# Fifty-five products of zeros in a two-layer kernel on eight cores

## The chip, the cores and the metric

The kernel runs on all eight NeuronCores of one Trainium2 chip. Each core takes one sequence of 512 tokens of width 256 and runs the same program on it; the cores exchange nothing. The time is that of the slowest core, in microseconds of the device, and lower is better.

## The reference

Four blocks follow each other, each with a residual and a layer norm (x is 8 x 512 x 256):

```python
x = _layernorm(x + attn0(x))     # q*cumsum(k*v)*denom, then Wo;  q,k,v = x@Wq.T, x@Wk.T, x@Wv.T
x = _layernorm(x + ffn0(x))      # 704 hidden: down(silu(gate(x)) * up(x)), integer weights with scales
x = _layernorm(x + attn1(x))     # layer norm, Mamba-2 of 8 heads beside a gelu MLP of 1024, plus residual
x = _layernorm(x + ffn1(x))      # 704 hidden, ternary weights with scales
```

What the change touches lies in attn0 and ffn0 and at the start of ffn1.

## The kernel before, in words

The program is written by hand for the five engines. The dictionary `STEPS` holds for each engine the list of its steps in the order in which it executes them; a name such as ("up0", 0, 3) is a step, here the fourth pair of column tiles of ffn0's up projection for the first half of the tokens (256 of 512). Each engine runs its list from the top; semaphores hold a step back until its inputs are there.

TensorE's list begins with attn0. Twenty products of a tile of zeros, `warm`, come first (line 665). Then for half 0 follow k, v and q, each 12 products of 128x256 in f16 (line 427: the weights and the tokens are split into a high and a low part, and three of the four cross products are summed), and out, 8 products in f32 with Wo (line 478). For half 1 follow k, v, q; then "tr" 0, four transposes of the normed tokens of half 0 (line 486); then out of half 1. Now comes ffn0: up0 in six steps for half 0, of 12 products each but the last. Between the fourth and the fifth stands ("restsum", 0), line 673, which sums the remainders of the integer weights over the partitions. DVE compares the sum with zero (line 1157, `exact`), and ("branch", 0) makes TensorE's program jump by this to one of two copies of the steps up to ("join", 0), one with and one without the low parts of the weights. The same is done for ffn1 with ("restsum", 1), ("branch", 1).

DVE's steps around the change: "split" makes the low part of the tokens (line 910, `early<-early`) that k needs; "v" multiplies k and v (line 929), "cum" sums over the tokens (line 939), "vh" multiplies by q (line 945) and releases out; "lo" makes the low parts of the weights (line 918), which v0, q0 and the up0 steps wait for; "tr" makes the low part tl (line 910) of the turned tokens, which up0 waits for. ScalarE makes the high parts (lines 710, 712), copies k (749), normalises (799), makes th (754) and sums the remainders (line 740, steps "rest"); restsum waits for the last of these.

Outputs of TensorE go to eight banks in turn, in the order of the list `ORDER`. A step asks for its bank with `fill`, which waits until the step eight places earlier has been read, and `ready` adds to the bank's semaphore with the last product. `BANK_USE` is made of the steps that are in `FILLS`; "warm" is not in it, so steps of that name leave the banks and counts of the others as they are.

Of the kernel before, what the change touches and what calls it, by code (L numbers as in the profile page):

```python
# [91 lines left out]
def piece_with(n, k, c0):  # L92
    for i, (ks, cs) in enumerate(pieces(n)):
# [7 lines left out]

STEPS = {
# [10 lines left out]
        ("turned", 2), ("fc2", 1), ("turned", 3), ("tq", 0), ("restsum", 1), ("wout", 1), ("branch", 1),  # L113
# [3 lines left out]
    ],  # L117
    "act": [
# [1245 lines left out]
```

## Time and profile before

| | us |
|---|---|
| median of 3 runs | 144.02 |
| lowest and highest run | 143.11 and 144.28 |
| span of the profiled execution (slowest core) | 141.1 |
| spans of the eight cores | 139.5 to 141.1 |
| TensorE busy of the span, on the slowest core | 120.2 (85%) |
| DVE, ScalarE, GpSimd busy | 100.9, 92.6, 57.5 |

The span runs from the first to the last instruction of a core. The profiled execution's own device time is not recorded apart from its span; 2.9 us lie between its span and the median of the runs, and where a time is derived below, span plus 2.9 stands for it. Times in the rows are microseconds from the start of the core's span. A TensorE row holds the start of the first product, the time to the modelled end of the last, the line, and the count; a group's end includes some time in which the next product already runs. "PEclk" is the granted clock of TensorE: 1.00 is 2.4 GHz and 0.50 is 1.2 GHz.

### The profile page before, as it was taken

What the parts mean: (1) busy time and instruction counts of PE and PEld (TensorE: products, weight loads), DVE (VectorE), ACT (ScalarE), POOL (GpSimd) and SP (SyncE); (2) the same over time, 40 slices, a digit from 0 to 9 for tenths busy, and PEclk for the clock granted to TensorE, in tenths of its full rate; (3) what the DMA queues carried; (4) which work ended last, traced back from release to release, by engine and by line L of the source; (5) the groups of instructions that cost most, each with busy time, mean ns of one, the idle gap of its engine ahead of it and who ended that gap; (6) DMA issues with size and microseconds to landing.
All of it is one profiled execution on the core that took longest, in us unless ns stands there. A gap on an engine that the chain in (4) does not pass through costs nothing.

```text
span 141.1 us, 2534 instructions; the slowest of 8 cores (139.5 to 141.1 us)
## 1 busy us (share of the span) xinstructions
PE 120.2 (85%) x876; PEld 93.3 (66%) x876; DVE 100.9 (72%) x217; ACT 92.6 (66%) x166; POOL 57.5 (41%) x108
## 2 busy tenths in 40 slices
PE   6595958987995599999999999999999999699610
PEld 4384836877784377847578545579899988588400
DVE  0359668939889665969969769799965037499960
ACT  3444687897769559956996989663915502967341
POOL 7200120077168338720299424100067603357681
PEclk9999996899999999999999999999999999999996
DMA  4999999991000000000297000000000000000022
GB/s 110 199 311 325 314 331 216 298 315 52 0 7 0 5 5 2 0 0 0 78 331 225 2 0 0 7 0 0 0 5 0 0 0 5 0 2 0 0 84 74
DMA packets 3983, 11.65 MB, mean 83 GB/s; under 512 B 512, under 2 KB 2048, under 8 KB 3584
## 3 DMA queue, kind: packets, MB, share of 16 engines
q1 hardware_dynamic: 3968, 11.44, 26.7%
q8 instruction: 10, 0.16, 0.4%
q14 instruction: 5, 0.04, 0.1%
HBM read 10.92 MB, written 0.52 MB: 81 GB/s over the span
## 4 chain that ended last, share of the span: by engine, by line
PE 62%; ACT 9%; DMA 7%; DVE 7%; POOL 4%; issue 4%; SPq 4%; POOLq 0%; DVEq 0%
PE bank L427 37%; DMA stage_a<-in_up0b 7%; PE bank L478 7%; PE bank L605 5%; PE bank L596 3%; PE bank L615 2%; PE bank L623 2%; PE bank L587 2%; DVE hsl L910 1%; ACT xn L793 1%; SPq L369 1%; ACT ffn_w L710 1%; PE bank L644 1%; POOL rs_ffn L1207 1%; ACT hat L799 1%
## 5 line engine op out<-in xcount | busy, mean ns | idle before, releaser
L1221 POOL TENSOR_TENSOR hl<-h,hh 128x256 f16<-128x256 f32 x20 | 16.3, 823 | 12.1 <-ACT hh L784 12.1
L768 ACT ACTIVATE sg<-bank,cols 128x256 f32<-128x256 f32 x20 | 9.3, 470 | 7.5 <-PE bank L427 7.4
L427 PE MATMUL bank<-th,ffn_w 128*128 128x256 f16 x60 | 12.3, 284 | 1.7 <-issue 1.3
L999 DVE SCALAR_TENSOR_TENSOR h<-bank,cols,sg 128x256 f32<-128x256 f32 (+1 forms) x24 | 11.1, 478 | 3.6 <-ACT sg L768 3.5
L1295 POOL TENSOR_TENSOR yy<-yy,zs 128x512 f32<-128x512 f32 x4 | 5.4, 1344 | 15.2 <-DVE yy L1133 15.2
L427 PE MATMUL bank<-tl,ffn_w 128*128 128x256 f16 x44 | 10.9, 279 | 0.0
L427 PE MATMUL bank<-fc_hi,ffn_w 128*128 128x256 f16 x64 | 10.8, 272 | 0.0
L427 PE MATMUL bank<-th,up_hi 128*128 128x256 f16 x44 | 9.9, 273 | 0.2 <-DVE tl L910 0.2
L427 PE MATMUL bank<-tl,up_hi 128*128 128x256 f16 x44 | 9.9, 273 | 0.0
L427 PE MATMUL bank<-early,attn_w 128*128 128x256 f16 x72 | 8.2, 273 | 1.7 <-DVE early L910 1.7
L1203 POOL TENSOR_SCALAR ve_attn<-mv_attn 128x2 f32<-128x2 f32 x2 | 0.5, 234 | 22.4 <-DVE mv_attn L958 22.4
L1087 DVE TENSOR_TENSOR_SCAN decay<-bank,entries 128x512 f32<-128x512 f32 x8 | 9.3, 1206 | 0.0
L784 ACT CAST hh<-h 128x256 f16<-128x256 f32 x20 | 7.7, 400 | 2.0 <-DVE h L999 1.9
L427 PEld LDWEIGHTS bank<-early,attn_w 128*128 128x128 f16 x72 | 7.0, 98 | 3.1 <-DVE early L910 2.2
L427 PE MATMUL bank<-fc_lo,ffn_w 128*128 128x256 f16 x32 | 8.7, 272 | 0.0
L605 PEld LDWEIGHTS bank<-early,decay 128*128 128x128 f32 x64 | 7.6, 192 | 1.0 <-issue 0.8
L427 PEld LDWEIGHTS bank<-th,ffn_w 128*128 128x128 f16 x60 | 6.1, 102 | 3.0 <-issue 2.0
L867 ACT ACTIVATE early<-bank,cols 128x512 f32<-128x512 f32 x8 | 5.5, 684 | 3.9 <-PE bank L427 2.6
L605 PE MATMUL bank<-early,decay 128*128 128x64 f32 x64 | 7.7, 273 | 0.0
L478 PE MATMUL bank<-wo,early 128*128 128x256 f32 x16 | 5.0, 463 | 3.1 <-DVE early L945 3.1
L478 PE MATMUL bank<-wout,attn_w 128*128 128x256 f32 x32 | 7.3, 381 | 0.0
L910 DVE TENSOR_TENSOR tl<-bank,th 128x512 f16<-128x512 f32 x4 | 2.8, 690 | 5.7 <-ACT th L754 5.7
(209 smaller groups left out, 372.1 us busy)
## 6 DMA issues: line engine op xcount, KB each, us to landing
stage_c<-in_dn SPq DMA_DIRECT2D x2, 768.0 KB, 10.9
stage_a<-in_up SPq DMA_DIRECT2D x1, 1408.0 KB, 7.7
stage_b<-in_fc SPq DMA_DIRECT2D x1, 1024.0 KB, 18.6
stage_a<-in_fc SPq DMA_DIRECT2D x1, 1024.0 KB, 7.7
stage_a<-in_up0b SPq DMA_DIRECT2D x1, 896.0 KB, 10.2
decay<-in_wssm SPq DMA_DIRECT2D x1, 776.0 KB, 14.1
early<-in_xt SPq DMA_DIRECT2D x2, 256.0 KB, 5.4
stage_a<-in_up0a SPq DMA_DIRECT2D x1, 512.0 KB, 7.0
```

What stands on the lines that cost most here:

```text
L427: op = mm(dst, left, right, start=first and n == 0, stop=last and n == len(pairs) - 1, skip_group_check=True)
L478: last = mm(dst[:, j * D:(j + 1) * D], act32[:, k, tile_tokens(i)], direct[w][:, k, :], start=k == 0 and j == 0, stop=k == nk - 1, skip_gr ...
L596: ready(mm(dst[:], bc32[part, 0, tile_tokens(c)], bc32[part, 1:, tile_tokens(c)], start=True, stop=True), name)
L605: last = mm(dst[:, h * HD:(h + 1) * HD], E[:, c, h, :], xdt[:, c % 2, h, :], start=True, stop=True)
L768: nc.scalar.activation(sg[:, q % 3, :], src[:, 0:HT], ACT.Silu, scale=scale[:, 2 * p:2 * p + 1]).then_inc(f["sg"], 1)
L784: nc.scalar.copy(hh[:, p, tokens(h)], h32[:, q % 3, :]).then_inc(f["hh"], 1)
L867: nc.scalar.activation(gl32[:, t % 2, :], src[:], ACT.Gelu_apprx_tanh, bias=col["fc1b"][:, t:t + 1], scale=1 / WS).then_inc(gl_done, 1)
L910: return v.tensor_tensor(out_, src, high, ALU.subtract)
L999: v.scalar_tensor_tensor(out=h32[p0:P, q % 3, :], in0=src[p0:P, c0:c0 + HT], scalar=scale[p0:P, t:t + 1], in1=sg[p0:P, q % 3, :], op0=ALU. ...
L1087: v.tensor_tensor_scan(E[:, c, g * GH:(g + 1) * GH, :].rearrange("p h t -> p (h t)"), src[:], entries[:], 0.0, ALU.mult, ALU.add).then_inc ...
L1221: g.tensor_tensor(hl[:, p, tokens(h)], h32[:, q % 3, :], hh[:, p, tokens(h)], ALU.subtract).then_inc(f["hl"], 1)
L1295: g.tensor_tensor(yy[:, c, :], yy[:, c, :], zs[:, c, :], ALU.mult).then_inc(yg_done, 1)
```

## The change

No order of any engine's steps changes. Seven steps ("warm", name, n) are put into TensorE's list, with 8 + 3 + 12 + 12 + 12 + 5 + 3 = 55 products in all. Each multiplies the tile of zeros by itself, n times, with 128 rows and 256 columns in f16, into the bank of the step that it is named after; the step itself starts its bank anew. The function that does it is there already and was not called:

```python
            def keep_warm(name, n):

                dst = fill(name)
                for _ in range(n):
                    mm(dst[:, 0:HT], warm[:, 0:P], warm[:], start=True, stop=True)
```

The lists, TensorE alone, where they differ:

```diff
-        ("k", 0), ("v", 0), ("q", 0), ("out", 0), ("k", 1), ("v", 1), ("q", 1), ("tr", 0), ("out", 1), ("up0", 0, 0),
-        ("up0", 0, 1), ("up0", 0, 2), ("up0", 0, 3), ("restsum", 0), ("branch", 0), ("up0", 0, 4), ("up0", 0, 5),
...
+        ("warm", "k0", 8), ("k", 0), ("warm", "v0", 3), ("v", 0), ("q", 0), ("out", 0), ("k", 1), ("v", 1),
+        ("warm", "q1", 12), ("q", 1), ("warm", "tr0", 12), ("tr", 0), ("out", 1), ("up0", 0, 0), ("up0", 0, 1),
+        ("warm", "up0_0_2", 12), ("up0", 0, 2), ("up0", 0, 3), ("restsum", 0), ("warm", "up0_0_4", 5), ("branch", 0),
...
-        ("up1", 0, 0), ("up1", 0, 1), ("up1", 0, 2), ("up1", 0, 3), ("tq", 1), ("up1", 0, 4), ("up1", 0, 5),
...
+        ("branch", 1), ("up1", 0, 0), ("up1", 0, 1), ("up1", 0, 2), ("up1", 0, 3), ("tq", 1), ("up1", 0, 4),
+        ("warm", "up1_0_5", 3), ("up1", 0, 5), ("up1", 1, 0), ("up1", 1, 1), ("up1", 1, 2), ("down1", 0),
```

## Rows read from the trace of the kernel before

**Rows 1.** Cores: span and mean granted clock of each.

```profile
core 0: 141.1 us, clock 0.979
core 1: 141.1 us, clock 0.976
core 2: 140.8 us, clock 0.985
...
core 6: 139.5 us, clock 0.986
```

**Rows 2.** Stretches of TensorE, cores 0, 6, 1: length, busy, PEclk, DMA share, GB/s.

```profile
23.00:24.00 1.00, 1.00 (x4) 0.50 1.04 164
...
23.00:24.00 1.00, 1.00 (x9) 1.00 0.97 141
...
33.00:34.00 1.00, 1.00 (x7) 0.50 0.13 53
```

**Rows 3.** Timeline of TensorE, the restsum of cores 0, 1, 2, 6: start, length, work.

```profile
30.49 0.73 PE L673 MATMUL bank<-rest,allone 128*128 128x1 f32 x6
...
29.37 0.80 PE L673 MATMUL bank<-rest,allone 128*128 128x1 f32 x6 [0.72 <-ACT decay L740]
...
30.26 0.80 PE L673 MATMUL bank<-rest,allone 128*128 128x1 f32 x6 [0.55 <-ACT decay L740]
...
28.79 0.73 PE L673 MATMUL bank<-rest,allone 128*128 128x1 f32 x6
```

**Rows 4.** Timeline of TensorE on core 0, 1 to 33 us.

```profile
1.11 4.45 PE L665 MATMUL bank<-warm 128*128 128x256 f16 x20 [1.11 <-DVE warm L903]
7.23 4.10 PE L427 MATMUL bank<-early,attn_w 128*128 128x256 f16 x36 [1.67 <-DVE early L910]
13.00 1.97 PE L478 MATMUL bank<-wo,early 128*128 128x256 f32 x8 [1.67 <-DVE early L945]
14.80 4.09 PE L427 MATMUL bank<-early,attn_w 128*128 128x256 f16 x36
19.73 0.63 PE L486 MATMUL bank<-ident,xa 128*128 128x128 f32 x4 [0.83 <-ACT xa L799]
21.77 2.98 PE L478 MATMUL bank<-wo,early 128*128 128x256 f32 x8 [1.41 <-DVE early L945]
...
32.56 0.27 PE L427 MATMUL bank<-th,ffn_w 128*128 128x256 f16 x1 [1.34 <-issue]
```

**Rows 5.** Timeline of DVE on core 0, 10 to 32 us.

```profile
10.06 0.69 DVE L929 TENSOR_TENSOR early<-early,bank 128x512 f32<-128x512 f32 x1 [0.90 <-PE bank L427]
...
20.93 0.69 DVE L945 SCALAR_TENSOR_TENSOR early<-bank,early 128x512 f32<-128x512 f32 x1
...
22.74 0.68 DVE L910 TENSOR_TENSOR tl<-bank,th 128x512 f16<-128x512 f32 x1
...
31.25 0.15 DVE L1157 TENSOR_SCALAR exact<-bank 1x1 int32<-1x1 f32 x1 [2.19 <-PE bank L673]
```

**Rows 6.** Timeline of TensorE on core 6, 21 to 24 us.

```profile
21.75 1.97 PE L478 MATMUL bank<-wo,early 128*128 128x256 f32 x8 [1.37 <-DVE early L945]
23.55 0.27 PE L427 MATMUL bank<-th,ffn_w 128*128 128x256 f16 x1
```

**Rows 7.** Timeline of ScalarE on core 0: the remainders of dn0.

```profile
28.44 1.47 ACT L740 ACTIVATE decay<-ffn_w 128x1536 f16<-128x1536 f16 x1
```

**Rows 8.** Timeline of TensorE, core 1 from v0, core 2 from k0.

```profile
9.00 2.78 PE L427 MATMUL bank<-early,attn_w 128*128 128x256 f16 x24 [1.31 <-DVE attn_w L918]
...
7.57 5.49 PE L427 MATMUL bank<-early,attn_w 128*128 128x256 f16 x36 [2.01 <-DVE early L910]
14.72 1.53 PE L478 MATMUL bank<-wo,early 128*128 128x256 f32 x6 [1.67 <-DVE early L945]
```

**Rows 9.** Timeline of TensorE on core 0, the last product of up1_0_5 and the next.

```profile
122.80 0.27 PE L427 MATMUL bank<-tl,up_hi 128*128 128x256 f16 x1
123.25 0.27 PE L427 MATMUL bank<-th,up_hi 128*128 128x256 f16 x1 [0.18 <-DVE tl L910]
```

More of the change, by code:

```diff
@@ L103 @@
     "pe": [
[9 rows of a table removed]
-        ("turned", 2), ("fc2", 1), ("turned", 3), ("tq", 0), ("restsum", 1), ("wout", 1), ("branch", 1),
[3 rows of a table removed]
[14 rows of a table added]
     ],
```

18 rows, old and new, of the table STEPS are left out of this document.

## The prediction

> **What bounds the kernel now.** I began with the spans of the eight cores, because the time is that of the slowest and the cores run the same program. The profiled execution spans 141.1 us on core 0; core 6 needs 139.5 [rows 1]. So 1.6 us separate cores that do identical work, and the first question is where. The granted clock by microsecond answers half of it: core 0 has a granted clock of 0.50 at 23 to 24 us, that is 1.2 GHz instead of 2.4, where core 6 has 1.00 [rows 2]. The second view is TensorE's timeline: the reader should find in it the start of ("restsum", 0), line 673, which ends the first part of the program, because the branch on exact weights hangs on it. It starts at 30.49 on core 0 and 28.79 on core 6, at 30.26 on core 2 [rows 3]. Subtract these from the spans: 141.1 - 30.49 = 110.6, 139.5 - 28.79 = 110.7, 140.8 - 30.26 = 110.5. In seven of the eight cores, these three among them, the difference lies between 110.5 and 110.8. Everything behind that point is therefore as rigid as one block: **a core's span is the start of restsum plus 110.6**, and a microsecond won or lost ahead of it is a microsecond of the end. Core 1 is the exception, 141.1 - 29.37 = 111.7: a second fall of the clock, to 0.50 at 33 to 34 us [rows 2], costs it 1.1 more behind the branch.
>
> What sets the start of restsum? On core 0 TensorE itself. Before the fall it did little: q1's last product is issued at 14.80 + 36 x 0.109 = 18.73, then stand only four transposes (19.73, 0.63 us) until out1 starts at 21.77, released by DVE's vh1, which runs 20.93 to 21.62 [rows 4, 5]. Then the eight f32 products of out1 take 2.98 us against 1.97 for the same eight of out0 [rows 4], and the first products of up0 are slow too. From there on core 6 shows the undisturbed pace: up0 from 23.55 to restsum at 28.79, 48 products, 5.24 us, **0.109 us each without a pause** [rows 3, 6]. Both cores start out1 together (21.77 and 21.75), so the low clock costs core 0 30.49 - 28.79 = 1.70 us. ScalarE's last input to restsum, the check of dn0's remainders, starts at 28.44 on core 0 and takes 1.47 with a short read behind it [rows 7]; it ends near 30.0, just before TensorE arrives.
>
> **The change, part by part.** Each zero product has the shape of the 128x256 f16 products above: 0.109 us at full clock, and at the low one 4.45 / 20 = 0.22 as in the warm-up [rows 4]. None of the seven blocks waits for anything new: it asks for a bank that the next named step asks for anyway, and the last users of these banks (none for the first four; out0 for up0_0_2; q1 for up0_0_4; the check for up1_0_5) are finished by then. No DMA, no DVE, ScalarE or GpSimd instruction is added; what queues behind a block is TensorE's own stream. In that stream there is no way round, so each block is either under an idle gap or it is a cost in full.
>
> Eight before k0: the warm-up ends at 5.56 and k0 starts at 7.23, waiting for DVE [rows 4]. 8 x 0.109 = 0.87, or 8 x 0.22 = 1.76 at the low clock, against a gap of 1.67: cost 0 to 0.09, taken as 0.
>
> Three before v0: k0, v0 and q0 run without a pause on core 0 and DVE's product of k and v is waiting for v0 (0.90 idle) [rows 5], so 3 x 0.109 = 0.33 goes on the path to out0: 13.00 becomes 13.33. Where v0 has to wait for its weights, as on core 1 (1.31 idle [rows 8]), it costs nothing. Ends 0 and 0.33; I take 0.33 for core 0.
>
> Twelve before q1, twelve before tr0: 1.31 us each. From 13.33: out0 1.80 (start to start, 13.00 to 14.80 [rows 4]) gives 15.13; k1 and v1, 24 products, 17.75; block 19.06; q1 20.37; block 21.68; four transposes, 0.63 less 0.17 of pipeline end (4.09 - 36 x 0.109), 22.14. So q1 is finished 0.4 us before vh1 wants it at 20.93, and out1 starts at 22.14 instead of 21.77: 0.37 us too late, of which 0.33 are the three products of v0. The idle that lowered the clock is gone; if the clock holds, out1 takes 1.80 and up0_0_0 can start at 23.94. It also needs tl, 22.74 to 23.42 before [rows 5]; with the transposes 22.14 + 0.17 and ScalarE's copy ahead of it I have it at 23.6, so TensorE stays the bound.
>
> Twelve before up0_0_2: here the traces show no gap at all; the 48 products of core 6 are back to back. So 1.31 us are a cost, unless DVE's weights come later than TensorE. The lower end is ScalarE: with up0_0_1 done near 26.6 its dn0 check starts about 28.05 and ends at 29.7, so without this block restsum would start at 29.7 at the earliest; **the block costs 0.8 to 1.31**. Sum for core 0: 23.94 + 24 x 0.109 = 26.56, block 27.87, 24 more 30.49. Restsum at **30.49, the same as before**: what the clock gives back (1.70) the blocks take (0.37 + 1.31).
>
> Here a rule of the Trainium skill gives another sum. Core 6 shows 0.109 us per pair of weight load and product [rows 3, 6]. The page "TensorE: Matmul & The Clock Gate", section "Back-to-back issue gap", gives 81 ns per pair at 128 columns and 131 at 512 in a sustained stream; between them that is, as an estimate, 98 ns at 256. By it the 39 products on this path would cost 0.4 us less. The measured rate decides, and the sum above goes by it.
>
> Five before the branch: restsum ends 31.22 and up0_0_4 starts 32.56, with DVE's check at 31.25 to 31.40 and the rest the branch's own time [rows 4, 5]. 5 x 0.109 = 0.55 lies in these 1.34 us: 0, or 0.36 if the branch waited for them (31.77 against 31.40). I take 0. It, and the denser stream ahead, leave less idle before core 1's second fall.
>
> Three before up1_0_5: its last product starts at 122.80, the next step at 123.25 when tl has come [rows 9]. 122.91 + 3 x 0.109 = 123.24: it fills the gap to 0.01 us. Cost 0 to 0.1, taken as 0.
>
> **The other cores.** Core 6 does all this without a lost clock to win back: out1 starts with core 0's, so restsum moves from 28.79 to 30.2 (v0's block hidden) or 30.5, its span from 139.5 to 140.8 to 141.2. Core 1 goes to about 30.6 and 141.2 if its second fall disappears. Core 2 is the awkward one: its 36 first products start at 7.57 and take 5.49 us instead of 4.10 [rows 4, 8], the low clock again, after a gap that the eight products now close. With k0 to out0 as on core 0 (5.77) plus 0.33 it starts out0 at 13.67 instead of 14.72, and restsum, 30.49 - 13.33 = 17.16 later, at 30.83: span 141.4. So the cores draw together at 140.8 to 141.4, instead of 139.5 to 141.1. **Slowest core 141.3.** Between the span and the median of the three runs lie 144.02 - 141.1 = 2.9 us, which nothing here touches: 144.2 us, 0.1% more. What one measurement can tell from no change is about 1% (its three runs spread from 143.11 to 144.28).
>
> **The rivals.** *The blocks are hidden.* If up0_0_2 has to wait anyway (weights or bank), restsum comes at ScalarE's 29.7 on every core: 29.7 + 110.6 + 2.9 = 143.2. For it: the clock's fall is certainly what separates the cores. Against it: core 6's unbroken 48 products. To be faster by over 1% (below 142.6) all eight cores would have to start restsum before 29.1, which core 6 and one other do now without any block.
>
> *The blocks land on a core that is late already.* If the low clock of core 2 at its start stays in spite of the eight products, out0 starts at 14.72, and where four blocks are in series behind it nothing can be caught up any more: now it recovers from 14.72 to a restsum at 30.26, 15.5 later, thereafter 17.2 later, 31.9. Span 142.5, time 145.4; up to 145.7 with v0's block too. It decides from an out0 later than about 14. For it: one core or two in eight show the slow start; against it: TensorE will have no pause from 1.11 to about 7.
>
> *The change doesn't do what it says*: products of zeros don't hold the clock. Then core 0 keeps its 1.70 loss and pays the blocks as well: 32.2, span 142.8, 145.7. Against it: 20 products of zeros are all that ran before k0, and k0, v0 and q0 then took 4.10 us for 36, full clock [rows 4].
>
> **How the numbers follow.** Forecast 0.60 (own range 143.6 to 144.8), hidden blocks 0.15, late core 0.17, no hold 0.08. Faster by over 1%: 0.07, the better half of the hidden case. Slower by over 1% (above 145.5): half of the late core and most of the last, 0.14. Within 1%: 0.79. The range reaches from the hidden case to the late core: 143.0 to 145.6.
>
> **What would show it.** Right: a granted clock of 1.00 from 7 us to the end of the products on all cores; restsum between 30.2 and 30.9 on all eight, spans within 0.7 us of each other; out1's eight products in 1.97; out1 released by TensorE's own order and no longer by vh1; no idle ahead of up0_0_2's block. Wrong: an idle gap between the block and up0_0_2, or a restsum released by ScalarE at 29.7 (hidden); out0 after 14 on some core (late); 0.50 anywhere in 20 to 36 us (no hold). What would upset all of it is a block behind 110.6 that turns out on the path.

## The result and the profile after

The changed kernel is slower: 147.69 and 147.87 us against a median of 143.93 (143.11 to 144.28) for the kernel before, a ratio of 1.027 (95% interval 1.021 to 1.034). Two further executions took 161 us, with two and four cores at a mean granted clock of 0.86 to 0.87; executions in which the cores of one half of the chip lag like this, or that lie over 1.5% above the fastest of their kernel, are left out of this ratio and of those below (in e9, the last, two of eight), but not of the medians below. The forecast was 144.2, with 143.0 to 145.6 as its range; the time lies above it.

The profiled execution spans 146.1 us on its slowest core, with 110 instructions more (2644 against 2534), which are 55 weight loads and 55 products. First the spans and clocks of the cores, which answer to [rows 1]:

```profile
core 0: 146.1 us, clock 0.963
core 1: 144.7 us, clock 0.973
core 2: 145.4 us, clock 0.962
...
core 6: 144.9 us, clock 0.983
```

The cores lie within 1.4 us of each other, all of them 3.6 to 6.0 us above their former spans. TensorE's timeline on core 0 (start, length, engine, line, work, and in brackets the idle time ahead with what ended it) answers to [rows 4], with the join behind it:

```profile
1.11 4.45 PE L666 MATMUL bank<-warm 128*128 128x256 f16 x20 [1.11 <-DVE warm L904]
5.35 1.09 PE L495 MATMUL bank<-warm 128*128 128x256 f16 x8
7.44 1.49 PE L428 MATMUL bank<-early,attn_w 128*128 128x256 f16 x12 [1.00 <-DVE early L911]
8.77 0.49 PE L495 MATMUL bank<-warm 128*128 128x256 f16 x3
...
13.54 1.97 PE L479 MATMUL bank<-wo,early 128*128 128x256 f32 x8 [1.67 <-DVE early L946]
...
20.58 1.47 PE L495 MATMUL bank<-warm 128*128 128x256 f16 x12
21.89 0.60 PE L487 MATMUL bank<-ident,xa 128*128 128x128 f32 x4
22.46 1.97 PE L479 MATMUL bank<-wo,early 128*128 128x256 f32 x8
...
26.88 1.47 PE L495 MATMUL bank<-warm 128*128 128x256 f16 x12
28.19 0.27 PE L428 MATMUL bank<-th,ffn_w 128*128 128x256 f16 x1
...
30.81 0.73 PE L674 MATMUL bank<-rest,allone 128*128 128x1 f32 x6
31.40 0.71 PE L495 MATMUL bank<-warm 128*128 128x256 f16 x5
33.03 0.27 PE L428 MATMUL bank<-th,ffn_w 128*128 128x256 f16 x1 [0.92 <-issue]
...
47.83 0.28 PE L428 MATMUL bank<-ffn_w,hh 128*128 128x256 f16 x1 [0.99 <-POOL hl L1222]
...
51.64 0.38 PE L428 MATMUL bank<-wssm_hi,hsh 128*128 128x264 f16 x1 [2.98 <-issue]
```

Down to the branch it reads as the prediction has it: out1's eight products take 1.97 us instead of 2.98, nothing stands idle ahead of up0_0_2's block, and restsum starts at 30.81 (30.49 in [rows 3]). The last line is the news. It is the first product of ("small", 0), right behind ("join", 0), where TensorE leaves the copy of the steps that it has run and jumps over the other copy. Before, the same product waited 0.62 us, for DVE:

```profile
48.81 0.29 PE L427 MATMUL bank<-wssm_hi,hsh 128*128 128x264 f16 x1 [0.62 <-DVE hsl L910]
```

Now it waits 2.98 us, and "issue" says that no semaphore, none of the kernel's own DMA transfers and no other engine ended this wait. All eight cores have it, between 2.62 and 3.08 us. To see what it costs, cut each span at the start of restsum and at this product (microseconds, worked out from the rows of each core; means of eight cores, and the lowest and highest):

| | restsum starts | restsum to join | join to end |
|---|---|---|---|
| before | 29.72 (28.79 to 30.53) | 18.51 (18.31 to 19.48) | 92.27 (92.16 to 92.42) |
| after | 30.71 (30.41 to 30.96) | 20.49 (20.19 to 20.83) | 94.27 (93.60 to 94.83) |

On core 0 the three parts give the whole difference: 30.81 + 20.83 + 94.46 = 146.1 against 30.49 + 18.32 + 92.29 = 141.1, that is 0.3, 2.5 and 2.2 us. (The times differ by 3.9 us and the two profiled spans by 5.0, because the profiled execution of the kernel before was 1.1 us quicker than that kernel's median; the section on the prediction comes back to this.) The third part is the clock. Stretches of TensorE behind the join (length, busy share and instructions of TensorE, its weight loads, DVE, ScalarE and GpSimd; then the granted clock, the DMA share and GB/s): core 0 before the change, then core 0 and core 6 after it:

```profile
49.00:50.00 1.00, 1.00 (x11) 0.87 (x10) 0.97 (x2) 0.31 (x1) 0.00 (x0) 1.00 0.00 0
...
51.00:52.00 1.00, 0.36 (x2) 0.29 (x3) 0.71 (x5) 0.00 (x0) 0.16 (x1) 0.50 0.00 0
52.00:53.00 1.00, 1.00 (x7) 0.69 (x5) 0.00 (x0) 0.00 (x0) 0.92 (x3) 0.50 0.06 16
...
56.00:57.00 1.00, 1.00 (x6) 0.49 (x5) 0.00 (x0) 0.07 (x1) 0.60 (x4) 0.67 0.00 0
57.00:58.00 1.00, 1.00 (x12) 0.90 (x10) 0.20 (x2) 0.76 (x4) 0.00 (x0) 1.00 0.00 0
...
51.00:52.00 1.00, 0.70 (x4) 0.54 (x5) 0.73 (x5) 0.00 (x0) 0.14 (x1) 0.68 0.08 16
52.00:53.00 1.00, 1.00 (x7) 0.66 (x6) 0.00 (x0) 0.21 (x1) 0.92 (x3) 0.50 0.00 0
53.00:54.00 1.00, 1.00 (x6) 0.72 (x5) 0.17 (x1) 0.17 (x1) 0.75 (x4) 0.50 0.03 8
54.00:55.00 1.00, 1.00 (x5) 0.33 (x4) 0.34 (x2) 0.38 (x1) 0.84 (x4) 0.61 0.00 0
55.00:56.00 1.00, 1.00 (x8) 0.61 (x7) 0.00 (x0) 0.18 (x1) 0.92 (x3) 1.00 0.00 0
```

Behind the wait the granted clock is 0.50, 1.2 GHz, on all eight cores; before, it was 1.00 there. Where it is low from 51.36 to 54.78 (core 6), the part behind the join is 1.35 us longer than its usual 92.25; where it is low from the first product at 51.64 to 56.66 (core 0), 2.2. So the loss has one origin, the wait at the join, and two parts: about 2.1 us of the wait itself (20.49 against some 18.4), and about 2.0 us of low clock that follows.

### The profile page after: what moved, and what is told of

Read it like the earlier page. It is cut to its first block, busy times and chain, and to the rows that moved or that the text cites. A ratio compares the mean times of both kernels' runs of the same rounds, so it can differ in the third digit from the quotient of the medians.

```text
span 146.1 us, 2644 instructions; the slowest of 8 cores (144.7 to 146.1 us)
## 1 busy us (share of the span) xinstructions
PE 126.5 (87%) x931; PEld 98.7 (68%) x931; DVE 101.2 (69%) x217; ACT 92.6 (63%) x166; POOL 57.7 (39%) x108
## 4 chain that ended last, share of the span: by engine, by line
PE 73%; ACT 6%; DVE 6%; issue 5%; POOL 4%; DMA 3%; SPq 0%; POOLq 0%; DVEq 0%
PE bank L428 44%; PE bank L479 8%; PE bank L606 5%; PE bank L495 4%; DMA early<-in_xt 3%; PE bank L597 3%; PE bank L588 2%; PE bank L616 2%; PE bank L624 2%; PE bank L487 1%; PE bank L645 1%; POOL rs_ffn L1208 1%; ACT hat L800 1%; ACT hh L785 1%; DVE early L940 1%
## 5 line engine op out<-in xcount | busy, mean ns | idle before, releaser
L428 PE MATMUL bank<-th,ffn_w 128*128 128x256 f16 x60 | 11.8, 273 | 1.3 <-issue 0.9
L1280 POOL TENSOR_TENSOR early<-early,decs 128x512 f32<-128x512 f32 x3 | 3.1, 1043 | 10.4 <-PE bank L624 6.6
L495 PE MATMUL bank<-warm 128*128 128x256 f16 x55 | 7.2, 273 | 0.0
```

The lines of the kernel that those rows point to most:

```text
L428: op = mm(dst, left, right, start=first and n == 0, stop=last and n == len(pairs) - 1, skip_group_check=True)
L495: mm(dst[:, 0:HT], warm[:, 0:P], warm[:], start=True, stop=True)
```

## The experiments

**The theory.** Nothing that was added runs between restsum and the join except five products, so what changed there may be the code's place. TensorE's program is one list of instructions, a weight load and a product for each pair, and it holds both copies. Counted in the compiled program, the jump at the end of the copy that runs (the weights are exact) stood at instruction 583 and its target, the join, at 916; in the changed kernel 52 zero products ahead of it move these to 687 and 1020. If the instructions reach the engine in blocks, fetched ahead in sequence, then a jump whose target is in the next block finds it there, and one that passes over a whole block doesn't. The page's list of DMA queues has a row for such fetches, here of the changed kernel, packets, MB and share:

```profile
q8 instruction: 10, 0.16, 0.5%
```

That is 16 KB each. The rival: the zero products that are executed disturb something behind them, the clock or the banks, and the place of the code has no part in it.

The Trainium skill has this rule on its page "Runtime: NRT & Kernel Launch", section "Instruction fetch mechanics": an engine's instructions come in blocks of 256 (16 KiB), the next is fetched in sequence, and a taken branch to a target outside the two blocks at hand has to wait for a fetch. The runs below agree with it, and give it a price here of 2.6 to 3.2 us.

**e1: the kernel before, with 52 zero products only in the copy that is never run.** All that executes is as before; only the target moves, to 1020.

```diff
                 with pe.Else():
                     follow(both_ways, parts)
+                    if f == 0:
+                        for _ in range(52):
+                            mm(bank[BANK_USE["up0_1_5"][0]][:, 0:HT], warm[:, 0:P], warm[:], start=True, stop=True)
```

> The kernel before, with 52 products of zeros added only to the copy of the steps that the branch does not take, so that nothing that runs differs; only the place to which the taken copy jumps at its end moves by 104 instructions, to instruction 1020 of TensorE's program as in the changed kernel. Theory of the jump: the first product behind the join waits 2.6 to 3.1 us for nothing the profile shows, instead of 0.6 for DVE; spans go up by 2 to 4 us, time 146 to 148. Rival, the executed products of zeros make the stall: no change, 0.6 us idle released by DVE, time 143.9.

Measured: ratio 1.030 (1.022 to 1.038), as slow as the change itself. On its cores 0 and 2 the join reads

```profile
52.91 0.38 PE L427 MATMUL bank<-wssm_hi,hsh 128*128 128x264 f16 x1 [2.64 <-issue]
...
49.75 0.27 PE L427 MATMUL bank<-wssm_hi,hsh 128*128 128x264 f16 x1 [2.70 <-issue]
```

and so on all eight, 2.62 to 3.18 us. Code that no engine ever executes costs 3%: it is the place of the code. The products that are executed are not needed for the wait.

The fall of the clock does not always follow. On cores 2 and 6 the granted clock stays at 1.00 behind waits of 2.70 and 2.62 us, and the parts behind the join, 92.15 and 91.99, lose nothing; on the other six the clock falls to 0.50, and the part takes 93.23 to 94.91. Core 2 (stretches as above):

```profile
50.00:51.00 1.00, 1.00 (x12) 0.87 (x10) 0.13 (x2) 0.38 (x1) 0.70 (x3) 1.00 0.05 16
```

**e2: the change whole, but the other copy made shorter.** It leaves out the low parts of the weights there too, so that the target goes back to 916 (what this leaves out lies in the copy that isn't run).

```diff
                 with pe.Else():
+                    skipped.update(EXACT[f] if f == 0 else ())
                     follow(both_ways, parts)
+                    skipped.clear()
```

> The changed kernel with all 55 products run, but the copy that the branch does not take is made without the low parts of the weights too (it leaves out their contribution where weights are not exact, which never happens with these inputs). That takes 52 products out of it, and the jump's target goes back to instruction 916 as in the kernel before. Theory of the jump: the stall is gone, restsum stays at 30.4 to 31.0, behind it the 110.6 us of the kernel before hold, spans 141.0 to 141.6, time 144.2. Rival, the executed products: stall of 2.6 us or more stays, time 147.8.

Measured: 143.61 us, ratio 0.996 (0.992 to 1.000). All 55 products run, and the wait is gone on every core; core 0:

```profile
48.49 0.29 PE L428 MATMUL bank<-wssm_hi,hsh 128*128 128x264 f16 x1 [0.62 <-DVE hsl L913]
```

Restsum starts at 30.02 to 30.91, the join comes 18.31 to 18.48 later and the end another 92.15 to 92.47: 110.6 behind restsum again, with spans of 140.7 to 141.6. This is the kernel that the prediction describes.

**e3 and e4: zero products of 512 columns, half as many.** Fewer instructions move the target less: e3 (4 before k0, 6 before q1, 6 before tr0, 3 before the branch, the other three blocks left out) has it at 954, e4 (the seven blocks, with 4, 2, 6, 6, 6, 3 and 2) at 970. I had counted the edges of the blocks as multiples of 256 from the kernel's own first instruction, so that both lay short of 1024.

```diff
-                    mm(dst[:, 0:HT], warm[:, 0:P], warm[:], start=True, stop=True)
+                    mm(dst[:, 0:2 * HT], warm[:, 0:P], warm[:].unsqueeze(1).to_broadcast([P, 2, HT]), start=True, stop=True)
```

> Only the blocks that lie under idle time, and as products of 512 columns, half as many for the same time: 4 before k0, 6 before q1, 6 before tr0, 3 before the branch; none before v0, up0_0_2, up1_0_5. The target moves by 38 instructions to 954. Theory of the jump: 70 instructions are left in the block that has been fetched, enough to cover the next fetch, no stall; no fall of the clock, restsum 28.8 to 29.8 on all cores, slowest span 139.7 to 140.4, time 142.6 to 143.3. Rival, the executed products make the stall: time 145 or more.

> The changed kernel with its seven blocks as products of 512 columns, half as many (4, 2, 6, 6, 6, 3, 2), the same time on TensorE within 0.2 us. 27 of them stand before the join, so that the target is instruction 970 and 54 instructions are left in the block. Theory of the jump: stall gone or mostly gone (under 1 us), restsum 30.4 to 31.1, time 144.0 to 145.0. Rival, the time of the products on TensorE makes the stall: 147.8 as in the changed kernel.

Both missed: e3 147.4 us, ratio 1.021 (1.011 to 1.030), e4 148.0, ratio 1.027 (1.018 to 1.036). But how they missed shows where the edge is. In e3, core 0, two products run behind the join and the third waits:

```profile
48.25 0.29 PE L428 MATMUL bank<-wssm_hi,hsh 128*128 128x264 f16 x1 [1.05 <-DVE hsl L911]
48.37 0.28 PE L428 MATMUL bank<-wssm_lo,hsh 128*128 128x264 f16 x1
49.63 0.38 PE L428 MATMUL bank<-wssm_hi,hsl 128*128 128x264 f16 x1 [0.98 <-issue]
```

On seven of its cores (all but core 2) the clock falls to 0.50 as well, and the part behind the join takes 93.76 to 96.41 us. In e4, core 0, the first one waits, in full:

```profile
51.28 0.27 PE L428 MATMUL bank<-wssm_hi,hsh 128*128 128x264 f16 x1 [2.80 <-issue]
```

So there is an edge between 954 and 970, a few instructions behind 954. I take 962, as if 62 instructions stood ahead of the kernel's own (no run shows these 62 themselves); with blocks of 256 the other edges are then 450, 706 and 1218.

**e8: twelve zero products in the copy that is never run,** the kernel before otherwise (as e1, with `range(12)`). The target is 940: by the edge at 962, 22 instructions can still run.

> The kernel before with 12 products added to the copy that is not taken: target 940. With an edge at 962, 22 instructions of the fetched block are left behind the target, three waits and 9 products, about 1 us of work against some 2 us that the next fetch still needs after the step could start. Theory with that edge: TensorE starts the step on DVE's release, runs about 9 products and then waits 0.8 to 1.3 us for nothing the profile shows; time 145 to 146.5. If the edge were at 1024: no stall, 144.5.

Measured: 144.98 us, ratio 1.005 (1.002 to 1.009). Core 0:

```profile
49.26 0.29 PE L427 MATMUL bank<-wssm_hi,hsh 128*128 128x264 f16 x1 [0.63 <-DVE hsl L913]
...
50.17 0.28 PE L427 MATMUL bank<-wssm_hi,hsl 128*128 128x264 f16 x1
51.55 0.27 PE L427 MATMUL bank<-wssm_hi,hsh 128*128 128x264 f16 x1 [1.11 <-issue]
```

DVE releases the step as before, nine products run, and the tenth waits, 0.36 to 1.24 us by core. The place of the wait moves with the target and stays at about instruction 960. The stretches of core 0 around this wait:

```profile
51.00:52.00 1.00, 0.45 (x4) 0.38 (x4) 0.73 (x6) 0.00 (x0) 0.19 (x1) 1.00 0.00 0
52.00:53.00 1.00, 1.00 (x7) 0.42 (x5) 0.34 (x2) 0.38 (x1) 0.91 (x3) 1.00 0.00 0
```

The granted clock holds at 1.00 behind the join, here and on the seven other cores, and core 0's part behind the join is 93.44, about 1.2 more than 92.25: the wait alone.

**e5: more zero products, not fewer.** To the change come 14 before out0, 14 before hs0 and 5 more before the branch. The jump is now at 753 and so itself in the block from 706 to 962; the target, 1114, is in the next one.

```diff
-("q", 0), ("out", 0)
+("q", 0), ("warm", "out0", 14), ("out", 0)
...
-("warm", "up0_0_4", 5), ("branch", 0)
+("warm", "up0_0_4", 10), ("branch", 0)
...
-("hs", 0), ("down0", 1), ("join", 0)
+("warm", "hs0", 14), ("hs", 0), ("down0", 1), ("join", 0)
```

> The changed kernel with 33 more products of zeros, all under idle time: 14 before out0, 10 instead of 5 before the branch, 14 before hs0 inside the copies. From the two cases that stall in full and the one that stalls after two products, I place the edges of the fetched blocks at 256 x k - 62 instructions of TensorE's program: 450, 706, 962. The changed kernel jumps from 687 (block before 706) to 1020 (two blocks on); here the jump stands at 753, past 706, so that the block of its target 1114 is the next one and is on its way some 45 instructions before the jump. Theory of the jump with these edges: no stall although there are more products than ever, the step behind the join is released by DVE again, restsum 30.4 to 31.3, time 143.8 to 144.8. Rival, what counts is how many instructions stand ahead of the join: a stall as in the changed kernel or longer, 147.8 or more.

Measured: 143.79 us, ratio 0.998 (0.995 to 1.000). Core 0:

```profile
48.69 0.29 PE L428 MATMUL bank<-wssm_hi,hsh 128*128 128x264 f16 x1 [0.62 <-DVE hsl L911]
```

So 33 products more, 19 ahead of the branch and 14 in each copy, take the wait away. A theory by which the products themselves disturb the join can't have that; one by which the distance from jump to target matters can't either without edges, for that distance grew from 333 to 361 instructions.

All counts, with the wait at the join that "issue" ended:

| kernel | jump | target | blocks of 256 | wait (us) |
|---|---|---|---|---|
| before, e6 | 583 | 916 | next one, 46 instructions left in it | none |
| e2 | 687 | 916 | next one, 46 left | none |
| e7 | 663 | 892 | next one, 70 left | none |
| e8 | 583 | 940 | next one, 22 left | 0.36 to 1.24 behind nine products |
| e3 | 621 | 954 | next one, 8 left | 0.98 to 1.94 behind two products |
| e4 | 637 | 970 | one passed over | 2.69 to 2.96 |
| after | 687 | 1020 | one passed over | 2.62 to 3.08 |
| e1 | 583 | 1020 | one passed over | 2.62 to 3.18 |
| e5 | 753 | 1114 | next one, 104 left | none |
| e9 | 727 | 1092 | next one, 126 left | none |

e9's jump at 727 needs an edge below it, that of the changed kernel at 687 one above: the edge in front of 962 lies between, 235 to 275 instructions away.

The traces hold the fetches themselves, as packets of the queue q8, each with its start and its landing. In the changed kernel, on core 0, TensorE's last work ahead of the join ends at 48.66; a packet of 16 KB starts at 48.74 and lands at 49.97, and the product behind the join starts at 51.64. In e5, on core 0, the packet in the same place of the order starts at 44.94 and lands at 46.07, and the product starts at 48.69. The stretches in which the two packets start show them as 16 GB/s (16 KB in one microsecond), the changed kernel first:

```profile
48.00:49.00 1.00, 0.66 (x6) 0.34 (x4) 0.46 (x1) 0.43 (x1) 0.00 (x0) 1.00 0.08 16
...
44.00:45.00 1.00, 1.00 (x11) 0.92 (x10) 0.97 (x2) 0.98 (x2) 1.00 (x2) 1.00 0.07 16
```

On all cores of the changed kernel, of e1 and of e4 a packet starts 0.07 to 0.66 us behind TensorE's last work, and the waiting product starts 1.59 to 1.68 us behind the packet's landing; in e3 and e8 the product that waits starts 1.26 to 1.57 us behind it. In e5 and e9 the packet has landed 2.2 us or more ahead of the product behind the join, which nothing but DVE holds up. So the wait is a fetch of instructions, and what the place of the code decides is whether it starts with the jump or ahead of it.

**e6: the count kept, the cheap blocks alone.** The warm-up is ten products of 512 columns instead of twenty of 256, which frees ten pairs; they go as five wide ones before q1 and five before tr0, and the target stays at 916.

```diff
-            for _ in range(WARM_UP):
-                mm(bank[NBANKS - 1][:, 0:HT], warm[:, 0:P], warm[:], start=True, stop=True)
+            for _ in range(WARM_UP // 2):
+                mm(bank[NBANKS - 1][:, 0:2 * HT], warm[:, 0:P], warm[:].unsqueeze(1).to_broadcast([P, 2, HT]), start=True, stop=True)
```

> Products of 512 columns: the 20 of the warm-up become 10 of the same total length, and only 5 before q1 and 5 before tr0 are added, so that no instruction behind them changes its place (jump at 583, target 916, as in the kernel before). Theory: no stall; no low clock at 21 to 26 us on any core; restsum 28.8 to 29.9 except where ScalarE is late, time 142.6 to 143.8, 0.5 to 1% faster than the kernel before. Rival, the clock's fall costs nothing at the end because cores wait elsewhere: no change.

It missed: 144.86 us, ratio 1.003 (0.999 to 1.007). The join shows no fetch wait on any core, but the 36 first products are slow on five of them, 5.48 us and more. Core 3:

```profile
7.87 6.88 PE L428 MATMUL bank<-early,attn_w 128*128 128x256 f16 x36 [2.31 <-DVE early L911]
16.15 1.10 PE L479 MATMUL bank<-wo,early 128*128 128x256 f32 x4 [1.40 <-DVE early L946]
...
31.61 0.80 PE L674 MATMUL bank<-rest,allone 128*128 128x1 f32 x6
```

6.88 us against 4.10 [rows 4], and restsum 1.1 us behind the latest core of the kernel before (30.53). In the changed kernel, with the eight products before k0, all eight cores start restsum between 30.41 and 30.96. That the block before k0 is missing is enough for this: with the old warm-up and no such block two cores start slowly in the kernel before, three in e1 and five in e8 (5.5 us and more for the 36), and none does in the kernels that have the block. Whether the new shape of the warm-up harms too was not told apart.

**e7: e2 without the twelve before up0_0_2** (again the copy that isn't run leaves out the low parts).

```diff
-        ("warm", "up0_0_2", 12), ("up0", 0, 2), ("up0", 0, 3), ("restsum", 0), ("warm", "up0_0_4", 5), ("branch", 0),
+        ("up0", 0, 2), ("up0", 0, 3), ("restsum", 0), ("warm", "up0_0_4", 5), ("branch", 0),
```

> The changed kernel with the untaken copy short (its low parts left out, as in the run before with that copy short) and without the 12 products before up0_0_2. The sum of the prediction priced them at 0.8 to 1.31 us on the path: restsum 29.4 to 30.1 instead of 30.0 to 30.9, time 142.6 to 143.2 against 143.6. Rival, they lay under a wait: restsum and time as with them.

Measured: 143.94 us, ratio 0.996 (0.992 to 1.000): no better than e2. Restsum does come earlier, 29.11 to 30.18 on seven cores, 0.73 us on average, and on five of these it now waits for ScalarE's check. On core 2 it is late instead, because ScalarE's check of the remainders is:

```profile
31.12 0.90 PE L674 MATMUL bank<-rest,allone 128*128 128x1 f32 x6 [1.76 <-ACT decay L743]
```

The slowest core sets the time, so the 0.73 us of the others don't show in this execution. They show in some: the two fastest of twelve took 142.67 and 142.70, where the fastest of e2 took 143.03.

**e9: both findings together.** Both copies complete; zero products where an idle gap is (8 before k0, 14 before out0, 12 before q1, 12 before tr0, 10 before the branch) and 16 before hs0, which bring the jump past the edge at 706; none before v0, up0_0_2 and up1_0_5. Against the changed kernel:

```diff
-        ("warm", "k0", 8), ("k", 0), ("warm", "v0", 3), ("v", 0), ("q", 0), ("out", 0), ("k", 1), ("v", 1),
+        ("warm", "k0", 8), ("k", 0), ("v", 0), ("q", 0), ("warm", "out0", 14), ("out", 0), ("k", 1), ("v", 1),
...
-        ("warm", "up0_0_2", 12), ("up0", 0, 2), ("up0", 0, 3), ("restsum", 0), ("warm", "up0_0_4", 5), ("branch", 0),
+        ("up0", 0, 2), ("up0", 0, 3), ("restsum", 0), ("warm", "up0_0_4", 10), ("branch", 0),
...
-("hs", 0), ("down0", 1), ("join", 0)
+("warm", "hs0", 16), ("hs", 0), ("down0", 1), ("join", 0)
...
-        ("warm", "up1_0_5", 3), ("up1", 0, 5)
+        ("up1", 0, 5)
```

> The whole kernel with both copies complete, and products of zeros only where TensorE is idle: 8 before k0, 14 before out0, 12 before q1, 12 before tr0, 10 before the branch, 16 before hs0; none before v0, up0_0_2, up1_0_5. The jump stands at 727, 21 instructions past the edge at 706, ahead of the last wait of down0 1, so the block of its target is on its way in time. Theory: no stall, no fall of the clock ahead of the join, restsum 29.0 to 30.2 (later only where ScalarE is late), time 142.6 to 143.6, 0.5 to 1% faster than the kernel before. Rival, 21 instructions are too few: a wait of 0.5 to 1.5 us behind the join, time 144.5 or more.

Measured: a median of 143.21 us against 143.93, ratio 0.992 (0.987 to 0.996): faster than both kernels, than the one before by 0.5% by the medians and 0.8% by the ratio. Core 1:

```profile
11.51 1.69 PE L495 MATMUL bank<-warm 128*128 128x256 f16 x14
13.34 1.97 PE L479 MATMUL bank<-wo,early 128*128 128x256 f32 x8
...
29.27 0.80 PE L674 MATMUL bank<-rest,allone 128*128 128x1 f32 x6
29.93 1.25 PE L495 MATMUL bank<-warm 128*128 128x256 f16 x10
31.41 0.27 PE L428 MATMUL bank<-th,ffn_w 128*128 128x256 f16 x1 [0.23 <-issue]
...
47.67 0.29 PE L428 MATMUL bank<-wssm_hi,hsh 128*128 128x264 f16 x1 [0.62 <-DVE hsl L911]
```

The 14 fill the 1.67 us that out0 waited for DVE, and the ten lie inside the branch: from restsum to up0_0_4 it takes 2.14 us as before (0.23 of it idle now instead of 1.34). Parts two and three, on all cores, are 18.32 to 18.40 and 92.14 to 92.39. What is left of the slowest core, 141.8 us, is a restsum at 31.28 that ScalarE's check holds up by 1.21 us.

## Why the prediction was wrong

**The step that failed** is "Everything behind that point is therefore as rigid as one block: a core's span is the start of restsum plus 110.6", together with "so each block is either under an idle gap or it is a cost in full". The trace of before supported the first on seven cores, because in it the place of the code was always the same; nothing in one trace can show what moves when the program gets longer. The blocks themselves wait for nothing new, as the prediction said. But what a block costs is more than its own time: the 104 instructions of the first six stand ahead of the jump's target and push it past an edge, and the jump then waits for a fetch. It cost 2.1 us at the join and 2.0 us of low clock behind it on the mean of the cores, and on core 0 2.5 and 2.2: 4.7 of the 5.0 us by which its span, 146.1, lies above the 141.1 that the sum gives this core (30.49 + 110.6). e1 shows it without any block executed, e2 shows the blocks without it. Why the clock fell behind the wait on all cores here and on six in e1 stays open.

None of the rivals was this one. The late core would have given 145.4 to 145.7 through an out0 after 14; the changed kernel has out0 at 13.54 on core 0 and between 12.70 and 13.90 on all. "A block behind 110.6 that turns out on the path" was named as what would upset all of it, and is not what happened either: the block before up1_0_5 is free (with it, in e2, 92.15 to 92.47 from join to end; before, 92.16 to 92.42).

**What held.** Restsum on core 0: forecast 30.49, measured 30.81, of which 0.21 is a k0 that DVE released later (7.44 against 7.23). From k0 to out0 the three products before v0 cost the forecast 0.33 (13.54 - 7.44 = 6.10, before 5.77). The twelve before up0_0_2 take 28.19 - 26.88 = 1.31, 0.109 each. (The estimate of 98 ns from the Trainium skill's page "TensorE: Matmul & The Clock Gate", section "Back-to-back issue gap", would have made it 1.18; the measurement decides.) The clock holds from k0 to the branch on all cores, as the credit of 1.70 us for out1 and up0 required, and core 2's slow start is gone. Out1 follows TensorE's own order on six cores; on cores 2 and 5 it still waits for vh1, 0.47 and 0.28 us. All eight cores start restsum within 0.55 us of each other; the forecast had 30.2 to 30.9. The five before the branch cost 0.02 us on average (2.14 against 2.12 us from restsum to up0_0_4), as taken, and core 1's second fall of the clock is gone.

**What was off by a little.** The price of the block before up0_0_2, 0.8 to 1.31, is 0.73 by e7 on seven cores, and nothing in the time, because one core falls back on ScalarE. That the blocks' pauses and the clock cancel out, so that nothing is gained by the change even with the code in its place, is what e2 measured: 143.61, ratio 0.996, within the 1% that was called no change.

**A term that was mis-sized** is the 2.9 us between span and time. In every execution whose time and spans are both on record, 1.7 to 1.9 us lie between the slowest core's span and the time (147.87 and 146.1 for the changed kernel). By that the profiled execution of the kernel before, 141.1, took about 142.9, below the fastest of its timed runs, 143.11: a single trace stood for the kernel and was a good one. With 1.75 in place of 2.9 the forecast span of 141.3 would have meant 143.05 us. The slowest spans of e2 are 141.2 to 142.5, some 0.5 above the forecast, so that 144.2 lies near e2's 143.61 partly by luck: the span was taken too short and the 2.9 too long.

## What to carry to other kernels

Where a program branches, count the instructions: an edit ahead of a jump's target can cost more by where it puts the code than by what it executes, and code that never runs can cost the same. When idle time ends with "issue" behind a jump, look for a packet of instructions that starts with the wait, compare the place of jump and target with the blocks, and move the target with harmless instructions, or fewer, until it lies in the next block with enough instructions ahead of its edge (here 46 were enough and 22 were not). Put fillers into idle gaps that the trace shows, and none where products stand back to back. Before a sum goes from spans to times, take the difference between the two from executions that have both.

## What the runs showed of the hardware

- A taken jump of TensorE into a block that was not fetched ahead waited 2.6 to 3.2 us: the fetch of 16 KB started with the jump and landed 0.9 to 1.3 us later, and the next product started another 1.6 to 1.7 us behind that (changed kernel, e1, e4). One into the next block waited when 22 or 8 instructions were left before its end (0.36 to 1.24 and 0.98 to 1.94 us), and not with 46.
- The same wait can cost about as much again through the clock: in the changed kernel all cores ran at 1.2 GHz behind it and lost 1.35 to 2.6 us there. It need not: in e1 two cores stayed at 2.4 GHz behind waits of 2.62 and 2.70 us. Of the shorter waits those of e3 (0.98 to 1.94 us) brought seven of eight cores to 1.2 GHz, those of e8 (0.36 to 1.24) none, so the length of the wait alone does not decide it.
- Ten zero products between restsum and the branch cost nothing: restsum to up0_0_4 is 2.06 to 2.15 us with ten (e5, e9) and 2.06 to 2.18 with none; the 1.34 us of idle time there [rows 4] are the branch's own.
